# Ternary weight tiles turned as 16-bit pairs through rotating buffers, and reordered feed-forward additions

## What was changed

A tile is now 8 bits wide after ScalarE (128 x 1024), two neighbouring rows of a weight matrix lie interleaved in it, and the DMA transpose moves each pair as one 16-bit element (128 x 512). Four tiles make a unit of 256 rows. Turned tiles go through five rotating buffers and ScalarE's results through three; three of four turned tiles are stored as they are, and the four combinations are made in a buffer of their own, one in each slot. Clipping moves ahead of the rounding, as a second VectorE operation on the f32 tile. In phase B the wait for b2 moves to its first use, and the additions of residual, attention part and differences get another order.

```diff
-    return {w: j for j, w in enumerate(where[:132])}
+    return {w: j for j, w in enumerate(where[:135])}
 ...
+        def quarter(i):
+
+            v, t = divmod(i % 32, 4)
+            return v, t, ((1, 1), (1, 0), (0, 0), (0, 1))[t] if i < 32 else ((0, 0), (0, 1), (1, 1), (1, 0))[t]
+
+        def load_tern(e, i, dst, done):
+
+            v, t, (fl, h) = quarter(i)
+            f = 2048 * fl + 256 * v
             if i < 32:
-                r = u + 16 * late
-                return e.dma_start(dst[:, :], dw1[128 * r:128 * (r + 1), :])
-            f = u + 16 * (1 - late)
-            return e.dma_start(dst[:, :].rearrange("p (r f) -> p r f", f=128),
-                               dw2[:, 128 * f:128 * (f + 1)].rearrange("(r p) f -> p r f", p=128))
+                e.dma_start(dst[:, :].rearrange("p (two d) -> p two d", two=2),
+                            dw1[f:f + 256, 512 * h:512 * (h + 1)].rearrange("(p two) d -> p two d", two=2)
+                            ).then_inc(done, 16)
+                return
+            for a in range(2):
+                n = 512 * h + 256 * a
+                e.dma_start(dst[:, 512 * a:512 * (a + 1)].rearrange("p (two f) -> p two f", two=2),
+                            dw2[n:n + 256, f:f + 256].rearrange("(p two) f -> p two f", two=2)
+                            ).then_inc(done, 16)
+
+        def loaded(i):
+
+            return 16 * ((64 + i) // 2 + 1) + 16 * max(0, (i - 32) // 2 + 1)
+
+        def plains(i):
+
+            return sum(m % 4 != 1 for m in range(i % ST, i + 1, ST))
 ...
-            stA = [sbA("stA%d" % i, [128, 2 * HB], BF16) for i in range(2)]
-            stB = sbA("stB", [128, 4 * HB], BF16)
-            wout = [sbA("wout%d" % i, [128, D], BF16) for i in range(2)]
+            st = [sbA("st%d" % i, [128, QT], F8) for i in range(ST)]
+            cmb = sbA("cmb", [128, 4 * QT], F8)
+            wout = [sbA("wout%d" % i, [128, D], F8) for i in range(3)]
 ...
                 def turn_w(i):
 
-                    u = i // 2
-                    e.wait_ge(s_tern, i + 1)
-                    if i % 2 == 0:
-                        if u >= 2:
-                            e.wait_ge(q_ce[u % 2], 16 * (u // 2))
-                            e.wait_ge(q_cl[u % 2], 32 * (u // 2))
-                        dst = stA[u % 2]
-                    else:
-                        if u >= 1:
-                            e.wait_ge(q_cl[(u - 1) % 2], 32 * ((u - 1) // 2 + 1))
-                        dst = stB
-                    e.dma_start(four(dst[:, 0:1024], 128), wout[i % 2][:, :],
-                                transpose=True).then_inc(q_turn[i % 4], 16)
+                    e.wait_ge(s_sub, i + 1)
+                    if i >= ST:
+                        e.wait_ge(s_comb, i - ST + 1)
+                        if (i - ST) % 4 != 1:
+                            e.wait_ge(q_pl[i % ST], 16 * plains(i - ST))
+                    e.dma_start(four(st[i % ST][:, :].bitcast(BF16), 128), wout[i % 3][:, :].bitcast(BF16),
+                                transpose=True).then_inc(q_turn[i % ST], 16)
+
+                def stored(units):
+
+                    for r in range(ST):
+                        e.wait_ge(q_pl[r], 16 * max(plains(i) for i in range(4 * units) if i % ST == r))
+                    e.wait_ge(q_c01, 16 * units)
+                    e.wait_ge(q_c23, 16 * units)
 
                 def at_slot(j):
                     if 1 <= j <= 64:
                         load_w(j + 1)
                     elif 66 <= j < 128:
                         load_w(j)
-                    if 67 <= j < 131:
-                        turn_w(j - 67)
+                    if 66 <= j < 130:
+                        turn_w(j - 66)
 ...
-                def store_early(u):
-                    e.wait_ge(q_turn[(2 * u) % 4], 16 * (u // 2 + 1))
-                    if u < 16:
-                        dst = dw1c[:, UNIT * u:UNIT * u + 2 * HB]
-                        e.dma_start(dst, stA[u % 2][:, :]).then_inc(q_ce[u % 2], 16)
-                    else:
-                        dst = of_w2(u - 16)[:, 0:2, :]
-                        e.dma_start(dst, four(stA[u % 2][:, :], HB)).then_inc(q_ce[u % 2], 16)
-
-                def store_late(u):
-                    e.wait_ge(s_comb, 4 * u + 4)
-                    if u < 16:
-                        at = UNIT * u + 2 * HB
-                        e.dma_start(dw1c[:, at:at + 4 * HB], stB[:, :]).then_inc(q_cl[u % 2], 16)
-                        e.dma_start(dw1c[:, at + 4 * HB:at + 5 * HB],
-                                    stA[u % 2][:, HB:2 * HB]).then_inc(q_cl[u % 2], 16)
-                    else:
-                        dst = of_w2(u - 16)
-                        e.dma_start(dst[:, 2:6, :], four(stB[:, :], HB)).then_inc(q_cl[u % 2], 16)
-                        e.dma_start(dst[:, 6, :], stA[u % 2][:, 0:HB]).then_inc(q_cl[u % 2], 16)
+                def of_unit(v, at, n):
+
+                    if v < 8:
+                        return dw1c[:, 7 * QT * v + QT * at:7 * QT * v + QT * (at + n)]
+                    return dw2c.ap().rearrange("p (q v n) -> p q v n", q=7, n=QT)[:, at:at + n, v - 8, :]
+
+                def store_plain(i):
+                    v, t = divmod(i, 4)
+                    src = st[i % ST][:, :]
+                    e.wait_ge(q_turn[i % ST], 16 * (i // ST + 1))
+                    e.dma_start(of_unit(v, (0, 0, 1, 2)[t], 1),
+                                src if v < 8 else four(src, QT)).then_inc(q_pl[i % ST], 16)
+
+                def store_comb(v, b, done):
+                    e.wait_ge(s_comb, 4 * v + 2 * b + 2)
+                    src = cmb[:, 2 * QT * b:2 * QT * (b + 1)]
+                    e.dma_start(of_unit(v, 3 + 2 * b, 2),
+                                src if v < 8 else four(src, QT)).then_inc(done, 16)
 
                 for c in range(CH + 1):
                     for s in range(8):
                         if s == 4 and c + 1 < CH:
                             spread(c + 1)
                         j = tern_at.get((c, s), 0)
-                        if j >= 67 and j % 2 == 1 and j < 131:
-                            store_early((j - 67) // 2)
-                        if j >= 69 and j % 2 == 1:
-                            store_late((j - 69) // 2)
+                        if j >= 71 and (j - 71) % 4 == 0 and (j - 71) // 4 < 16:
+                            store_comb((j - 71) // 4, 0, q_c01)
+                        if j >= 73 and (j - 73) % 4 == 0 and (j - 73) // 4 < 16:
+                            store_comb((j - 73) // 4, 1, q_c23)
+                        if 68 <= j < 132 and (j - 68) % 4 != 1:
+                            store_plain(j - 68)
 ...
                 def from_int(i):
                     e.wait_ge(s_int, i + 1)
-                    if i >= 2:
-                        e.wait_ge(q_turn[(i - 2) % 4], 16 * ((i - 2) // 4 + 1))
-                    e.activation(wout[i % 2][:, :], wstage[i % 2][:, :], AF.Identity,
-                                 bias=cbias[:, 2:3]).then_inc(s_sub, 1)
+                    if i >= 3:
+                        e.wait_ge(q_turn[(i - 3) % ST], 16 * ((i - 3) // ST + 1))
+                    w, o = wstage[i % 2][:, :], wout[i % 3][:, :]
+                    if i < 32:
+                        e.activation(o.rearrange("p (d two) -> p d two", two=2),
+                                     w.rearrange("p (two d) -> p d two", two=2),
+                                     AF.Identity, bias=cbias[:, 2:3], saturate=False).then_inc(s_sub, 1)
+                    else:
+                        o = o.rearrange("p (w a f two) -> p a w f two", w=2, a=2, two=2)
+                        w = w.rearrange("p (a two w f) -> p a w f two", a=2, two=2, w=2)
+                        for a in range(2):
+                            k = e.activation(o[:, a], w[:, a], AF.Identity, bias=cbias[:, 2:3],
+                                             saturate=False)
+                        k.then_inc(s_sub, 1)
 ...
                 def to_int(i):
-                    par = i % 2
-                    e.wait_ge(q_ld[par], 16 * ((64 + i) // 2 + 1))
-                    e.tensor_scalar(wstage[par][:, :], wstage[par][:, :],
-                                    colst[:, i // 32:i // 32 + 1], ROUND,
-                                    ALU.mult, ALU.add).then_inc(s_int, 1)
-
-                def clip(i):
-                    e.wait_ge(s_sub, i + 1)
-                    e.tensor_scalar(wout[i % 2][:, :], wout[i % 2][:, :], 1.0, -1.0,
-                                    ALU.min, ALU.max).then_inc(s_tern, 1)
+                    w = wstage[i % 2][:, :]
+                    e.wait_ge(q_ld[i % 2], loaded(i))
+                    e.tensor_scalar(w, w, colst[:, i // 32:i // 32 + 1], 1.0,
+                                    ALU.mult, ALU.min).then_inc(s_clip, 1)
+                    e.wait_ge(s_clip, i + 1)
+                    e.tensor_scalar(w, w, -1.0, ROUND, ALU.max, ALU.add).then_inc(s_int, 1)
 ...
```

(153 more changed lines are left out.)

## The program it belongs to

```python
xn = layernorm(x)
q, k, v = heads(xn @ W_q), heads(xn @ W_k), heads(xn @ W_v)      # 16 heads of 64
aK, aC = sigmoid(xn @ Wg_K + bg_K), sigmoid(xn @ Wg_C + bg_C)
# for every token t of a head:
C1 = aC[:, None] * C
G = aK[:, None] * G + outer(k, k @ C1)
S = outer(aK, aK) * S + outer(k, k)
C = C1 + outer(q, v)
o = q @ (S @ C - G)
attn = o_of_all_heads @ W_o

def ternary(w):
    scale = max(mean(abs(w)), 1e-8)
    return clip(round(w / scale), -1, 1)
h = gelu(xn @ ternary(W1).T + b1)        # W1: 4096 x 1024
ffn = h @ ternary(W2).T + b2             # W2: 1024 x 4096
y = x + attn + ffn
```

## Where the time went without the edit

| | us |
|---|---|
| median of 3 runs | 2177.54 |
| lowest and highest run | 2169.90, 2352.88 |
| the profiled execution, time | 2184.83 |
| the profiled execution, span of its slowest core (core 3) | 2183.3 |
| spans of the 8 cores | 2149.9 to 2183.3 |
| PE, DVE, ACT busy over the span | 1878.9, 1215.0, 906.6 |
| first and last of the 64 ternary tiles on ScalarE, start | 590.2, 1272.5 |

### Its profile

The page is one execution under the profiler, slowest core; times in us unless marked ns, Lnnn a source line. Parts: engine busy times, 40 slices in busy tenths (PEclk is TensorE's granted clock), DMA queues, the critical chain, the costliest instruction groups (busy, mean ns, idle before and its releaser), DMA issues.

```text
span 2183.3 us, 46139 instructions; the slowest of 8 cores (2149.9 to 2183.3 us)
## 1 busy us (share of the span) xinstructions
PE 1878.9 (86%) x17360; PEld 1191.6 (55%) x17360; DVE 1215.0 (56%) x2072; ACT 906.6 (42%) x1732; POOL 101.4 (5%) x139
## 2 busy tenths in 40 slices
PE   4799999999977677676867799899999999999998
PEld 2456555666635344343534357547575665657484
DVE  1344655655756546554655564456565747474756
ACT  3345666565644435343433444305142332324150
POOL 1000000000000101010101110000000000000000
PEclk8778999999989889887988899999999999999999
DMA  9853455535476646766675765320202021211211
GB/s 167 166 124 114 122 133 144 137 102 141 113 160 119 142 114 147 130 130 135 118 134 107 132 136 180 121 97 21 97 30 88 30 87 35 83 55 63 77 40 54
DMA packets 271999, 236.03 MB, mean 108 GB/s; under 512 B 173828, under 2 KB 225188, under 8 KB 270888
## 3 DMA queue, kind: packets, MB, share of 16 engines
q1 hardware_dynamic: 243384, 205.28, 36.2%
q0 software_dynamic: 28400, 27.79, 8.4%
HBM read 157.01 MB, written 47.19 MB: 94 GB/s over the span
## 4 chain that ended last, share of the span: by engine, by line
PE 51%; DMA 20%; DVE 10%; issue 6%; ACT 6%; SPq 3%; another core or an unknown queue 3%; POOL 1%; DVEq 0%; ACTq 0%; POOLq 0%
PE pD L687 9%; DMA stA<-wout 6%; PE pD L668 6%; PE pU L931 6%; DMA stB<-wout 5%; PE pD L731 5%; PE pB L931 4%; PE pS L931 4%; PE pS L953 3%; PE pB L953 3%; PE pT L931 2%; DMA w1comb<-stA 2%; DMA w2comb<-stA 2%; DMA yp_sb<-ypart 2%
## 5 line engine op out<-in xcount | busy, mean ns | idle before, releaser
L1058 ACT ACTIVATE wout<-wstage,cbias 128x1024 bf16<-128x1024 f32 x64 | 73.7, 1151 | 229.8 <-DMA stB<-wout 140.9
L731 PE MATMUL pD<-wo_sb,attn 128*128 128x512 bf16 x512 | 140.7, 431 | 32.2 <-ACT V_tm L1013 31.9
L668 PE MATMUL pD<-xn_fm,wk_sb 128*128 128x256 f16 x1024 | 133.2, 295 | 33.2 <-ACT K_fm L1010 28.3
L1221 DVE TENSOR_TENSOR M_sb<-pU,consts_s 128x512 bf16<-128x512 f32 x128 | 82.4, 686 | 135.3 <-PE pU L789 135.3
L687 PE MATMUL pD<-wv_sb,xn_fm 128*128 128x512 bf16 x512 | 129.5, 399 | 27.4 <-ACT V_tm L1013 26.0
L687 PE MATMUL pD<-wgc_sb,xn_fm 128*128 128x512 bf16 x512 | 138.0, 418 | 0.0
L668 PEld LDWEIGHTS pD<-xn_fm,wk_sb 128*128 128x128 bf16 x1024 | 105.4, 106 | 55.9 <-issue 34.9
L668 PE MATMUL pD<-xn_fm,wq_sb 128*128 128x256 f16 x1024 | 125.6, 281 | 11.2 <-DMA xn_fm<-xn_tm 4.5
L1019 ACT ACTIVATE e_scr<-pD 128x512 f32<-128x512 f32 x128 | 75.3, 597 | 142.5 <-PE pD L687 142.2
L1122 ACT ACTIVATE cpx<-pU 128x512 f32<-128x512 f32 x38 | 22.7, 598 | 260.6 <-PE pU L931 253.1
L687 PE MATMUL pD<-wgk_sb,xn_fm 128*128 128x512 bf16 x512 | 127.0, 393 | 0.0
(11 more groups left out here) (191 smaller groups left out, 3992.3 us busy)
## 6 DMA issues: line engine op xcount, KB each, us to landing
wstage<-w SPq DMA_DIRECT2D x128, 512.0 KB, 5.1
xB_sb<-x SPq DMA_DIRECT2D x32, 512.0 KB, 3.8
y<-xB_sb SPq DMA_DIRECT2D x32, 512.0 KB, 2.6
x_sb<-x SPq DMA_DIRECT2D x31, 512.0 KB, 5.1
ypart<-out_sb SPq DMA_DIRECT2D x32, 256.0 KB, 2.6
yp_sb<-ypart SPq DMA_DIRECT2D x32, 256.0 KB, 2.6
xnpart<-xn_fm SPq DMA_DIRECT2D x14, 512.0 KB, 6.8
W2q<-w2comb SPq DMA_DIRECT2D x7, 1024.0 KB, 12.8
```

The lines of the kernel that those rows point to most:

```text
L668: mm = e.matmul(out[:, 256 * b:256 * (b + 1)], w[:, D * k + 128 * j:D * k + 128 * (j + 1)], xn_fm[cc % 2][:, 256 * k:256 * (k + 1)], start ...
L731: mm = e.matmul(out[:, :], attn[cc % 2][:, 128 * k:128 * (k + 1)], W["wo"][:, D * k + 512 * h:D * k + 512 * (h + 1)], start=(k == 0), stop ...
L1058: e.activation(wout[i % 2][:, :], wstage[i % 2][:, :], AF.Identity, bias=cbias[:, 2:3]).then_inc(s_sub, 1)
L1221: return e.tensor_tensor(four(dst, 128), four(src[:, :], 128), mask[:, None, :].to_broadcast([128, 4, 128]), ALU.mult)
```

## Forecast, written ahead of the run

The prediction took TensorE to bound the kernel except in the ternary tile stage, paced by a ring of buffer waits. It summed 2177.5 - 147 (stage) - 10 (b2) - 8 (additions) = 2012 us, range 1950 to 2085.

## On the chip

The edit saved 10.1% of the run time.

| | before | after |
|---|---|---|
| median, us | 2177.62 | 1957.58 |
| lowest and highest run, us | 2169.90, 2352.88 | 1947.20, 1961.85 |
| span of the profiled execution (core 3 in both), us | 2183.3 | 1954.6 |
| the 64 ternary tiles on ScalarE, first to last start, us | 590.2 to 1272.5 (682.3) | 590.5 to 1096.4 (505.9) |
| last tile to the first addition of x in phase B, us | 146.9 | 133.2 |

The ratio is 0.8993 (95% interval 0.8944 to 0.9043), a gain of 10.1%. The spans differ by 228.7 us. The last three rows of the table give 176.4 + 13.7 + 38.9 = 229.0 us of it; the start is the same to 0.3 us.

What follows compares the result with a forecast made beforehand.

Steps and rivals of the forecast that it cites:

- TensorE bounds the kernel outside the tile stage: Whole kernel except the ternary tiles: TensorE sets the time, busy 189.81 of 200 us while weights are only summed.
- the pace of the sums: Ternary tile stage: at the matmul rate of the summing stage, 2275 in 200 us, its 682 us would take about 460.
- The ring: Tile stage: ScalarE waits 140.9 + 87.9 us for wout, whose turn waits for the single stB; more buffers break this.
- VectorE near to full: Tile stage: VectorE's load delays TensorE, adding 16% to 460 us; stage 535 us, a gain of about 147 us.
- the upper estimate: VectorE in the tile stage: one 8-bit combination of 1024 elements takes up to about 1200 ns, against 702 like bfloat16.
- The wait for b2: Phase B: the 16.0 us wait goes, of which 10 us were counted on the path.
- The other order of additions: Phase B: reordering the additions gives some 8 us.

## Afterwards

### Why the prediction was right in the outcome, and where its steps failed

The main cause of the gain is that ScalarE no longer waits, in its own slot, for a DMA transpose that was issued in that slot (a slot is the piece of a step in which one tile's work is queued on each engine). Before, its 64 ternary tiles stood 228.8 us for such transfers, which land 4.8 us (median) after they are issued, and as ScalarE works in order, the evictions for TensorE stood behind them. Three runs show it:

- A third output buffer for ScalarE, put alone into the old kernel, lets it wait for a transfer issued one slot earlier. The stage of these tiles went from 682.3 to 510.2 us (the whole change: 505.9 us) and the kernel to 0.9281 of its time (0.9242 to 0.9321). To make room a quarter of one weight matrix's rows was left out, with as many matmuls; with the same rows left out and a second stB in place of the third output buffer, the stage was 655.8 us.
- Putting the same-slot wait back into the new kernel (two output buffers, each transpose issued a slot later, all else kept) made the stage 632.3 us and the ratio 0.9542 in place of 0.8993.
- In the new kernel with two output buffers and three turned ones, and the transpose left in its earlier slot, the stage was 512.6 us.

Where the same-slot wait remains, the other parts of the change are worth 50 us of the stage (682.3 against 632.3); once it is gone, 4.3 (510.2 against 505.9). The second cause is phase B, the feed-forward layers: the new order of additions and the later wait for b2, alone in the old kernel, gave 0.9759, about 52 us.

The forecast was 2012 us with a range of 1950 to 2085; the kernel took 1957.58 us, inside it near its lower end. Step by step:

- **TensorE bounds the kernel outside the tile stage, and the stage could at best take the pace of the sums: held.** The stage went from 1533 to 2120 matmuls in 200 us, against 2269 while only sums are made. The granted clock there, 0.87 before, was 0.98 after; the old kernel with the third buffer alone had 0.97, and the new kernel with the same-slot wait put back 0.86, so the lower clock came with the waits.
- **The ring: ScalarE waits for the turned tile to leave wout, and "the turn waits for stores and combinations of the single stB", with half the transposed elements as further help: failed, and it was the step on the mechanism.** The first half was read rightly, ScalarE needed wout. The second was not what set the pace. The turns did wait for stores, 110.6 us in 20 of them, but with a second stB these waits were gone and the kernel still took 0.9887 of its time, with a stage of 655.8 us and 203.2 us of waits on ScalarE. With the third output buffer alone the turns waited 152.3 us for stores, and the stage was 510.2 us. What counted was the slot in which the turn is issued: it lands 4.8 us (median) later, and ScalarE stood still for it. Turning every tile of the new kernel twice (with four turned buffers) cost no time (stage 510.8 us, kernel 1945.54 us), so the halved transposes are not the gain either. That three output buffers and five turned ones put slots between a transfer and its reuse was right in kind, but one slot is enough: with two output and three turned buffers, and the turn still a slot early, the new kernel was as fast (0.8975, 0.8954 to 0.8995).
- **VectorE near to full, thus a stage of 535 us: mis-sized.** It was 505.9 us, 10% over the 460 of a stage at the pace of the sums where 16% was forecast. The load itself came as the upper estimate had it: two passes of 746 and 694 ns and a combination of 1219 ns on 8-bit data, 702 ns being the bfloat16 row of the same size. VectorE was busy 167 of 200 us. The old kernel with the third buffer has 147.9 of 200 us on VectorE and a stage of 510.2 us; that lighter load bought no shorter stage, which speaks against VectorE's load as what is left, though not cleanly, as that kernel still had 39.6 us of waits for transposes. What makes up the last 46 us stays open. The trace has a candidate that no run tested: the loads of the tiles. VectorE waits 30.7 us for them, where its first pass over a tile waited for nothing before (0.0 us of idle time); SyncE waits 102.6 us in all for ScalarE's passes before it issues them; and on the chain of work that ended last they are 8.7% of the stage, some 44 us:

```profile
SPq L426 <- ACT wout L1073: 58.8, 14, 6.3
SPq L426 <- ACT wout L1080: 43.8, 13, 5.7
DVE wstage L1292 <- DMA wstage<-w: 30.7, 8, 6.0
```

- **The wait for b2 worth 10 us: held, roughly.** The way from the last tile to the first addition of x went from 146.9 to 133.2 us, 13.7 us less; with phase B alone changed it was 133.7.
- **The other order of additions worth 8 us: mis-sized by a factor of five.** It gave 38.9 us. The forecast named no row for it, though the trace before had one: TensorE waited 15.3 + 14.6 us for additions in phase B, 15 waits of some 2 us in eight blocks. With the new order none is left. TensorE's busy time for the same matmuls fell by 730.46 - 720.74 = 9.7 us besides. TensorE was 96% busy there, and these waits came back in full.

That the total came near is in part luck. The limit of the stage had been worked out from measured paces, whatever the mechanism, and the change also held what was needed, the third output buffer and the earlier turn, which the forecast did not single out: the second stB alone, which answers to its own mechanism, gave 2140 to 2148 us, outside the range. Three terms were too small: 147 against 176 us for the stage, 8 against 39 for the order of additions, 10 against 14 for b2. That is some 64 us on the spans of the two profiled executions, which differ by 228.7 us; the medians differ by 220.0, and so the forecast was 54 us above the result.

On the 8-bit combinations, the Trainium skill, "VectorE: DVE Perf Modes", "What auto-detection actually checks", says that an operation on two tensors goes at the double rate only if every tensor is 16-bit with a step of plus or minus one. This trace agrees: 1219 ns for 1024 8-bit elements a partition against 702 ns for 1024 of bfloat16 in the kernel before.

### What to carry to other kernels

In a software pipeline of in-order engines, write down for each wait the slot in which the awaited transfer is issued and the slot in which it is awaited; where these are the same, the transfer's latency stands in the queue of that engine, and one more buffer or one slot's shift takes it out. A wait further back in the chain, here of the turn for a store, may be long and still not set the pace: give it a buffer alone and measure, before a change is built on it. Read a releaser "target<-source" as a transfer, and ask which end of it the waiting instruction needs. Where TensorE is 96% busy, as here, count its few remaining waits in full, and put whatever it doesn't need (residuals, the next block's differences) behind the addition that it does.

### What the runs showed of the hardware

- Half the elements did not make a small DMA transpose land much sooner: 128 x 1024 of bfloat16 in the kernel before landed after 4.8 us (median; 2.8 to 9.0), 128 x 512 pairs in the new one after 4.6 us (2.4 to 7.7). Doubling their number in the new kernel raised DMA's share from 0.65 to 0.79 with no loss of time.
- ScalarE's pass over an f32 tile that writes interleaved 8-bit pairs took 1379 ns for 1024 elements, and 834 ns for each half of 512, where the plain bfloat16 one took 1151 ns. SyncE's loads of later tiles waited 102.6 us in all for these passes (163.7 us for the plain ones before, when ScalarE stood for transposes); what the longer pass costs the stage was not tested.
- Between 100 and 300 us two cores of one execution can show a lower granted clock than the other six, with the same code before them: cores 2 and 3 in the profiles of before and of the new kernel (0.86 to 0.87), cores 0 and 1 in that of the old kernel with a third output buffer (0.88), the others 0.97 to 0.98; in the other five profiles no core did. Core 3 issued 2077 matmuls there in the kernel before, core 0 2212 (cores 0 and 3, the same window):

```profile
100.00:300.00 200.00, 183.65 (x2212) 116.16 (x2213) 117.44 (x219) 120.58 (x234) 6.91 (x6) 0.97 0.51 133
...
100.00:300.00 200.00, 186.96 (x2077) 115.92 (x2071) 111.13 (x210) 111.80 (x217) 6.51 (x6) 0.86 0.44 118
```

  The slowest core of these three executions is one of such a pair, and its tiles begin at 585 to 591 us, where the cores shown of the other executions have them from 572 to 576 us. So the stages, and not the spans, are compared above.
